# ScalarE's order in a graph attention kernel: selection copy ahead of the softmax weights, logit and column copies one slot earlier

**Profiler page.** How to read it: one execution, slowest core, us unless ns; L and a number is a source line. 1 busy time by engine, 2 the same in 40 slices (tenths; PEclk the granted TensorE clock), 3 DMA queues, 4 the chain that set the end, 5 groups by cost and what they waited for, 6 DMA issues and landing times.

```text
span 2521.9 us, 61235 instructions
## 1 busy us (share of the span) xinstructions
PE 2320.3 (92%) x17807; PEld 1784.8 (71%) x17807; DVE 2125.9 (84%) x5603; ACT 2049.1 (81%) x3408; POOL 1723.1 (68%) x1829
## 2 busy tenths in 40 slices
PE   3997899999999999999999999999999999999997
PEld 2775677777777777777777777777777777777775
DVE  4786699888888888888888888888888888888887
ACT  1343989888888888888888889888888888888894
POOL 3566777776777767767776677677667776777770
PEclk8998999999999999999999999999999999999999
DMA  6886444444344444434444444344444444444440
GB/s 182 280 297 227 125 129 131 130 126 118 113 127 117 118 117 127 116 116 120 125 117 114 118 124 122 115 118 123 119 118 118 125 118 116 121 124 118 129 116 24
DMA packets 167573, 330.18 MB, mean 131 GB/s; under 512 B 46331, under 2 KB 92001, under 8 KB 167378
## 3 DMA queue, kind: packets, MB, share of 16 engines
q0 software_dynamic: 90208, 252.28, 34.1%
q1 hardware_dynamic: 77202, 76.35, 10.1%
HBM read 273.42 MB, written 56.64 MB: 131 GB/s over the span
## 4 chain that ended last, share of the span: by engine, by line
PE 30%; DVE 25%; ACT 23%; issue 18%; DMA 2%; DVEq 1%; POOL 0%; SPq 0%; POOLq 0%; ACTq 0%
PE pm L952 9%; ACT e_buf L776 8%; DVE s_buf L1182 5%; ACT e_buf L753 5%; ACT e_buf L786 5%; DVE h_buf L1113 4%; DVE e_buf L1140 4%; PE z_ps L893 4%; PE z_ps L890 3%; DVE sel L1168 3%; PE z_ps L850 3%; PE pm L926 3%; PE pm L905 3%; ACT selT L772 2%; DVE yx L1156 1%
## 5 line engine op out<-in xcount | busy, mean ns | idle before, releaser
L658 POOL DMA_INDIRECT s_buf<-sent_rows,src_i x1605 | 1603.0, 999 | 630.4 <-issue 468.1
L952 PE MATMUL pm<-s_buf,sel 128*128 128x264 f32 x3210 | 817.0, 398 | 4.0 <-DVE y L1187 4.0
L1113 DVE SCALAR_TENSOR_TENSOR h_buf<-e_buf,z_ps 128x512 f32<-128x512 f32 (+1 forms) x856 | 538.4, 651 | 250.0 <-ACT e_buf L753 177.6
L952 PEld LDWEIGHTS pm<-s_buf,sel 128*128 128x128 f32 x3210 | 598.7, 197 | 88.2 <-DVE s_buf L1182 4.8
L893 PE MATMUL z_ps<-selT,r_buf 128*128 128x512 f32 (+1 forms) x1712 | 584.8, 423 | 0.0
L776 ACT ACTIVATE e_buf<-e_buf 128x1024 f32<-128x1024 f32 (+1 forms) x428 | 431.2, 1007 | 150.6 <-DVE e_buf L1140 140.0
L890 PE MATMUL z_ps<-ident,s_buf 128*128 128x128 f32 x3210 | 495.6, 274 | 25.7 <-DVE h_buf L1113 13.6
L890 PEld LDWEIGHTS z_ps<-ident,s_buf 128*128 128x128 f32 x3210 | 400.5, 141 | 138.6 <-DVE h_buf L1113 34.0
L1182 DVE TENSOR_TENSOR s_buf<-s_buf,pm 128x1024 f32<-128x1024 f32 (+1 forms) x428 | 487.2, 1138 | 1.6 <-ACT s_buf L764 1.6
L753 ACT ACTIVATE e_buf<-e_buf 128x512 f32<-128x512 f32 (+1 forms) x856 | 469.4, 597 | 6.9
L786 ACT ACTIVATE e_buf<-e_buf 128x1024 f32<-128x1024 f32 (+1 forms) x428 | 430.5, 1006 | 10.3
(11 more groups left out here) (108 smaller groups left out, 1510.0 us busy)
## 6 DMA issues: line engine op xcount, KB each, us to landing
r_buf<-received_rows SPq DMA_DIRECT2D x107, 256.0 KB
s_buf<-sent_rows,src_i POOLq DMA_INDIRECT x1605
received_rows<-rhl POOLq DMA_DIRECT2D x98, 256.0 KB, 3.3
x_buf<-in_x_dram SPq DMA_DIRECT2D x106, 128.0 KB
out_dram<-y_buf SPq DMA_DIRECT2D x106, 128.0 KB
sent_rows<-sr POOLq DMA_DIRECT2D x98, 128.0 KB, 3.1
xt<-in_x_dram SPq DMA_DIRECT2D x97, 128.0 KB, 3.5
sel<-dst_padded POOLq DMA_DIRECT2D x3, 781.5 KB, 6.2
```

The lines of the kernel that those rows point to most:

```text
L658: pool.indirect_dma_start(out=s_buf[:, k, t, 0:D], out_offset=None, in_=s_dram, in_offset=bass.IndirectOffsetOnAxis(ap=src_i[:, k, t:t + 1 ...
L952: last = pe.matmul(acc_ps, sel[:, j.buf, t, :], s_buf[:, j.buf, t, :], start=t == 0, stop=h == GROUPS - 1 and t + GROUPS >= TILES)
L1113: dve.scalar_tensor_tensor(h_buf[:, par, hf, 0:w], e_buf[:, par, hf, 0:w], 0.5, z_ps[:, par, hf, 0:w], ALU.subtract, ALU.mult).then_inc(h_ ...
```

**Old kernel.**

| | before |
|---|---|
| time, median of 3 runs | 2521.05 us (2517.63 to 2523.34) |
| profiled execution, its own time | 2523.52 us |
| its span | 2521.9 us |
| TensorE matmul busy | 2320.3 us (92%) |
| VectorE busy | 2125.9 us (84%) |
| ScalarE busy | 2049.1 us (81%) |
| GpSimd busy | 1723.1 us (68%) |
| gathers on GpSimd, L658, 1605 of them | 1603.0 us, 999 ns each, idle before them 630.4 us, of it issue 468.1 us |
| mean granted TensorE clock | 0.978 of full speed |
| period of a plain window (score products of slot 0 to the next, 1524.20 to 1544.46) | 20.26 us |
| period of a window with a turn of the loop (1501.62 to 1524.20) | 22.58 us |

**Computes.**

```python
def ref(nodes, senders, receivers, Wi, bi, Wj, bj, a_w, a_b):   # 12500 x 256 nodes, 200000 edges
    sent = jnp.einsum('ed,dhk->ehk', nodes[senders], Wi) + bi
    recv = jnp.einsum('ed,dhk->ehk', nodes[receivers], Wj) + bj
    x = mish(sent + recv)                      # x * tanh(softplus(x)), 8 heads of 32
    logits = jnp.einsum('ehk,k->eh', x, a_w) + a_b
    maxs = jax.ops.segment_max(logits, receivers, num_segments=n)
    unnorm = jnp.exp(logits - maxs[receivers])
    denom = jax.ops.segment_sum(unnorm, receivers, num_segments=n)
    weights = unnorm / denom[receivers]
    out = jax.ops.segment_sum(sent * weights[:, :, None], receivers, num_segments=n)
    return out.reshape(n, -1)
# result: layernorm(x + ref(x, ...)); the edges are sorted by receiver
```

**Change tried.** In ScalarE's slot the selection copy moves ahead of the weights (slot 0). The logit and column copies move from the top of slot 2 into slot 1, behind the selection copy and ahead of the square. No operation is added or removed, and no wait is dropped.

```diff
--- before.py
+++ after.py
@@ -732,7 +732,25 @@
 
                     par, cols = g % 2, width(g) * P
 
-                    if g == 2:
+                    j, h = behind(i, g, 1)
+                    if j.exists:
+                        act.wait_ge(ln_done, j.count(GROUPS, h + 1))
+                        w = width(h) * P
+                        for hf in range(2):
+                            act.activation(e_buf[:, 1 - par, hf, 0:w], e_buf[:, 1 - par, hf, 0:w], ACT.Exp,
+                                           scale=-1.0).then_inc(r_done, 1)
+
+                    if i.exists:
+                        act.wait_ge(z_done, i.count(GROUPS, g + 1))
+                        act.activation(e_buf[:, par, :, 0:cols], z_ps[:, par, :, 0:cols], ACT.Exp).then_inc(exp_done, 1)
+
+                    j, h = behind(i, g, -2)
+                    if j.exists:
+                        act.wait_ge(selT_tr, j.count(GROUPS, h + 1))
+                        w = width(h) * P
+                        act.activation(selT[:, par, 0:w], selT_ps[:, 0:w], ACT.Copy).then_inc(selT_done, 1)
+
+                    if g == 1:
                         b, m = i.shift(-1), i.shift(3)
                         if b.exists:
                             act.wait_ge(score_done, b.count(GROUPS, GROUPS))
@@ -745,18 +763,6 @@
                         if b.exists or m.exists:
                             last.then_inc(lt_done, 1)
 
-                    j, h = behind(i, g, 1)
-                    if j.exists:
-                        act.wait_ge(ln_done, j.count(GROUPS, h + 1))
-                        w = width(h) * P
-                        for hf in range(2):
-                            act.activation(e_buf[:, 1 - par, hf, 0:w], e_buf[:, 1 - par, hf, 0:w], ACT.Exp,
-                                           scale=-1.0).then_inc(r_done, 1)
-
-                    if i.exists:
-                        act.wait_ge(z_done, i.count(GROUPS, g + 1))
-                        act.activation(e_buf[:, par, :, 0:cols], z_ps[:, par, :, 0:cols], ACT.Exp).then_inc(exp_done, 1)
-
                     b = i.shift(-2)
                     if g == 0 and b.exists:
                         act.wait_ge(turned_done, b.count(1, 1))
@@ -764,12 +770,6 @@
                         act.activation(s_buf[:, b.buf, :, D:ROW],
                                        turned_ps[:, 0:TILES * HEADS].rearrange("p (j h) -> p j h", h=HEADS),
                                        ACT.Exp).then_inc(p_done, 1)
-
-                    j, h = behind(i, g, -2)
-                    if j.exists:
-                        act.wait_ge(selT_tr, j.count(GROUPS, h + 1))
-                        w = width(h) * P
-                        act.activation(selT[:, par, 0:w], selT_ps[:, 0:w], ACT.Copy).then_inc(selT_done, 1)
 
                     if i.exists:
                         act.wait_ge(cut_done, i.count(GROUPS, g + 1))
```

**After the run.** Faster: a run takes 1.4% less time than it did.

With the change the kernel takes 2485.4 us (median of 4 runs, 2482.71 to 2486.23) against 2522.2 us for the kernel before on the same chip: ratio 0.9855, 95% interval 0.9838 to 0.9872, some 37 us faster.

The account below looks back on a forecast made before the run. Outside the loop's turns a cycle between TensorE and ScalarE was taken to bind the kernel. Some 84 plain windows and 22 with a turn were to give 46 + 16 = 62 us: 2460 us, range 2438 to 2498.

Parts of the forecast that it names:

- TensorE's wait for the copies comes back in full in the plain windows: Score products on TensorE: copies come some 2.5 us earlier, so TensorE regains 0.55 us per plain window, 46 us.
- ScalarE's own chain becomes 0.48 + 0.2 us shorter: ScalarE's slots: selection copy fits into idle time, about 0.48 us off transpose to square; chain shortens by about 0.48 + 0.2 us.
- A window with a turn gains 0.7 to 0.8 us: 22 windows with a turn: of TensorE's 2 us waits 0.7 to 0.8 us counted as kept, 16 us in all.
- The way to a slower kernel: ScalarE's second slot: copies overfill 0.44 us, square 0.1 us later while VectorE's path binds; about 2532 us, slower 0.05.
- GpSimd's gathers: On GpSimd: fifteen gathers a window, about 1.3 us each, need 19.5 us; just fit 19.7 us and cap larger gains.

**Why the prediction was right in direction and range, and what in it was wrong.**

Forecast were 2460 us, with 2438 to 2498 us as range; the kernel took 2485.4 us. The gain was 37 us and not 62 us, and most of it came from something that the prediction does not have.

**The main cause of the gain: a fall of TensorE's clock that no longer happens.** Before, in each of the loop's 22 turns TensorE idled 2.0 us ahead of its score products, until ScalarE's column copy was done. Behind that, in 17 of the 22, the granted clock fell to the lower level, 1.2 GHz (0.62 of full speed on average over 4.47 us in the one looked at closely, for work that took 2.89 us at full clock), and the window took some 24.0 us and not 22.7 us. With the logit and column copies made one slot earlier that wait is gone, all 22 windows take 22.5 to 22.8 us, and they save 23.7 us together; with these copies alone moved the kernel took 2489.5 us. That it was the clock and not the late copy is shown by a run of the kernel before with eight transposes of no use in that gap of TensorE: they cut the idle stretch to 1.12 us, left the copies where they were, and brought 2522.5 us (the kernel before, measured beside it) to 2500.1 us. The Trainium skill, page "TensorE: Matmul & The Clock Gate", section "What's actually happening", says that the throttled state is the default, that activity releases it, and that the window of activity looked at runs free of the kernel. The trace fits this, as idle stretches of 1.98 to 2.06 us were followed by the lower clock 17 times and by full clock 5 times; that the phase decides between the two is not shown by a run.

**The step that failed: TensorE's wait for the copies comes back in full in the plain windows, 0.55 us each, 46 us in all.** The 84 plain windows gave 14.8 us, 0.18 us each. That wait was not on the path that sets the window. The chain of the kernel before in a plain window, part of it (start, us, what):

```profile
...
1546.11 0.28 PE pm L944
...
1546.84 0.49 ACT selT L772
1547.33 0.94 ACT e_buf L776
...
1554.62 0.19 ACT tcol L744
1554.80 0.53 ACT e_buf L753
1555.35 0.06 DVE h_buf L1113
...
1558.69 1.13 DVE s_buf L1182
1559.81 0.33 DVE fwd L1200
1560.15 0.33 DVE bwd L1201
1560.52 0.38 PE pm L933 x2
...
```

It does go from TensorE's transpose (L944) through the selection copy (L772), the square (L776) and the tcol copy (L744), as the prediction said, but it leaves ScalarE through the reciprocal's exponential (L753) to VectorE's product (L1113), its list and the scans (L1200, L1201), and reaches TensorE at the product behind them, L933, not at the score products. Most of what TensorE wins at the score products it stands idle a few microseconds later, at L933. The same view of the changed kernel:

```profile
...
1508.93 1.35 PE pm L952 x6
...
1510.31 0.05 DVE den L1145
...
1511.68 0.91 DVE s_buf L1182
1512.59 0.40 DVE y L1187
...
1515.10 0.42 DVE yx L1156
...
1516.31 1.13 DVE s_buf L1182
1517.44 0.33 DVE fwd L1200
1517.77 0.32 DVE bwd L1201
...
1518.14 0.38 PE pm L933 x2
...
```

ScalarE is off it in this window. What is left is a cycle of two engines: TensorE's last output product, 7.8 us of VectorE's list (1510.31 to 1518.1), TensorE to the next last product (12.3 us), 20.1 us in all. It had been only 0.17 us shorter than the old one. With VectorE's residual addition (L1156) cut to 8 of its 256 columns, 0.26 us shorter, the changed kernel took 2463.4 us, 22 us less, its plain windows were 0.20 us shorter, and TensorE's idle time before L933 fell from 0.45 us to 0.28 us: that cycle binds.

**ScalarE's own chain becomes 0.48 + 0.2 us shorter: right as a mechanism, worth 0.17 us in a plain window.** The 0.48 us are there, 0.80 us from weights to square became 0.32 us. They could pay only down to the floor of the cycle of VectorE and TensorE. With the selection copy moved alone the kernel took 2503.9 us and its plain windows 20.10 us; with the copies alone 2489.5 us and 20.18 us; with both 20.11 us. The two parts overlap in the plain windows: of the 0.17 us the selection copy alone brings all, the other copies alone 0.10 us.

**A window with a turn gains 0.7 to 0.8 us, 16 us in all: mis-sized, and for another reason.** The 22 windows gave 23.7 us. The prediction was made from one turn of 22.58 us at full clock, which was one of the 5 short ones. These 5 take 22.7 us on average and the 17 long ones 24.0 us, so the clock alone makes some 22 us (17 times 1.3 us). In a turn at full clock the change gives next to nothing, since the 2 us turn into other waits: in the changed kernel 0.86 us on VectorE's y (L952) and 0.87 us on its scans (L933) in the turn I looked at.

**The way to a slower kernel did not come.** It was that the logit and column copies don't fit into the 0.44 us of idle time and push the square back by 0.1 us in every window. They did push it back a little: in that slot the square starts 0.10 us (median) behind the end of the VectorE operation that it needs (L1140), and 0.03 us before the change. It cost nothing that shows, as ScalarE is off the chain. GpSimd's gathers don't bind either: its wait for output products is still 90.2 us between 400 and 2450 us, and the windows of the kernel with the short addition went down to 19.91 us.

So the forecast's range held by luck: an overestimate (46 us for 14.8 us) and an underestimate (16 us for 23.7 us) partly cancelled. Without the 22 us of the clock, on which the prediction did not count, the gain would by these numbers have been some 16 us and the time some 2506 us, outside the range.

**What to carry to other kernels.**

A wait of an engine is worth what it costs only if the engine does not wait again before the period closes: follow it to its next wait, here six microseconds on, and compare with the second-longest cycle before counting it. Where the repeats of a loop differ in length, read one of each kind and not just one, with the granted clock beside it. When an idle stretch of TensorE is followed by slower products, filling part of it with transposes of no use, while the wait still ends at the same time, tells whether the clock or the wait is the cost.

**What the runs showed of the hardware that I had not expected.**

- Idle stretches of TensorE of 1.98 to 2.06 us, with the engine 96% busy in the 9.7 us before the one shown (9.30 of 9.70 us), were followed by a fall of the granted clock in 17 of 22 turns of the kernel before, and in 13 of 22 with the selection copy moved alone. With idle stretches of up to 0.96 us in the changed kernel and of 1.11 to 1.14 us in the one with filler, no turn of the loop had a lower clock.
- In the long turn shown, four transposes at a granted clock of 0.50 took 1.11 us and not 0.66 us. The eight products of 128x264, at 0.65 on average, took 2.99 us and not 1.95 us, and the sixteen score products of 32 columns, at 0.71, took 0.81 us and not 0.65 us.
- VectorE stands 3.0 us at each turn of the loop with no wait that the profile shows (67.1 us, 22 times), and this was so in every kernel (63.6 to 67.1 us). In the turn looked at, the chain that ends in TensorE's 2 us wait begins with this stop. What VectorE does there wasn't tested.
